# A graph network on one core: long products in the first layer, the carry product behind the first maxima in the second

### What does this kernel compute?

```python
def layer0(x, e8, ...):                      # 6250 nodes, 200000 edges, 16 channels
    m = einsum('ei,ej,ijh->eh', x[col], e8, W_msg_tp) * norm
    m = silu(m) @ W_msg_lin * norm_lin
    agg = segment_sum(m, row, 6250)
    ...
def layer1(x, e16, ...):
    w_m = (e16 @ W_msg + b_msg).reshape(E, 16, -1)
    w_a = (e16 @ W_attn + b_attn).reshape(E, 16, -1)
    h = x[src][:, :, None]
    e1, e2 = w_m * h, w_a * h
    ex = exp(e2 - segment_max(e2, dst)[dst])
    attn = ex / segment_sum(ex, dst)[dst]
    return segment_sum(e1 * attn, dst).sum(axis=1)
x = layernorm(x + layer0(...)); x = layernorm(x + layer1(...))
```

### Which lines change?

In the first layer the product of `z` is one instruction over both groups, the three bf16 parts lie in one tile `sall`, and the three products into `stt` are one, after the fourth one-hot row. In the second layer VectorE makes the carry product after the next tile's first maxima instead of ahead of the products of the tile. It waits for `b_copied_out` in place of `b_summed`. TensorE turns the next tile but one at the head of its round, and does the gap's second matmul behind the sums 4 and 5. ScalarE copies `et` and masks two slots ahead of the refill of `ps`, two more behind it, and the last four behind the correction.

```diff
@@ -511,9 +511,7 @@
             z = tsb("z", [LANES, 2, J, D, DE])
             msg = tsb("msg", [LANES, 2, J, D])
             sact = tsb("sact", [LANES, 2, J, D])
-            s1 = tsb("s1", [LANES, 2, J, D], BF16)
-            s2 = tsb("s2", [LANES, 2, J, D], BF16)
-            s3 = tsb("s3", [LANES, 2, J, D], BF16)
+            sall = tsb("sall", [LANES, 2, 3, J, D], BF16)
             res = tsb("res", [LANES, 2, J, D])
             ohl = tsb("ohl", [LANES, 2, J, LO], BF16)
             stt = tsb("stt", [LANES, 2, 3, J, LO, D], BF16)
@@ -730,11 +728,10 @@
                     h = c % 2
 
                     v.wait_ge(gathered[c], 16 * (G + 1) * (t + 1))
-                    for g in range(G):
-                        these = slice(g * G4, (g + 1) * G4)
-                        v.tensor_tensor(z[:, h, these, :, :],
-                                        bg[:, c, g, :].rearrange("p (h j) -> p h j", h=D).unsqueeze(1).to_broadcast([LANES, G4, D, DE]),
-                                        e8[:, c, these, :].unsqueeze(2).to_broadcast([LANES, G4, D, DE]), ALU.mult).then_inc(z_done, 1)
+                    v.tensor_tensor(z[:, h, :, :, :].rearrange("p (g s) h j -> p g s h j", g=G),
+                                    bg[:, c, :, :].rearrange("p g (h j) -> p g h j", h=D).unsqueeze(2).to_broadcast([LANES, G, G4, D, DE]),
+                                    e8[:, c, :, :].rearrange("p (g s) j -> p g s j", g=G).unsqueeze(3).to_broadcast([LANES, G, G4, D, DE]),
+                                    ALU.mult).then_inc(z_done, 2)
                     v.wait_ge(words_in[c], 16 * (t + 1))
                     v.wait_ge(meta_in[c], 16 * (t + 1))
                     hilo = hl[:, c, :, :].bitcast(F32)
@@ -750,7 +747,7 @@
 
                     v.wait_ge(used, k + 1)
                     v.wait_ge(act_done, 2 * k + 2)
-                    v.tensor_tensor(res[:, h, :, :], sact[:, h, :, :], s1[:, h, :, :], ALU.subtract).then_inc(res_done, 1)
+                    v.tensor_tensor(res[:, h, :, :], sact[:, h, :, :], sall[:, h, 0, :, :], ALU.subtract).then_inc(res_done, 1)
                     rest_of(k, c)
                     v.wait_ge(hi_done, k + 1)
                     for i in range(J):
@@ -758,21 +755,19 @@
                                         ALU.is_equal).then_inc(ohh_done, 1)
                         if i == 0:
                             v.wait_ge(res_done, k + 1)
-                            v.tensor_copy(s2[:, h, :, :], res[:, h, :, :]).then_inc(s2_done, 1)
+                            v.tensor_copy(sall[:, h, 1, :, :], res[:, h, :, :]).then_inc(s2_done, 1)
                         if i == 2:
                             v.wait_ge(s2_done, k + 1)
-                            v.tensor_tensor(s3[:, h, :, :], res[:, h, :, :], s2[:, h, :, :], ALU.subtract).then_inc(s3_done, 1)
+                            v.tensor_tensor(sall[:, h, 2, :, :], res[:, h, :, :], sall[:, h, 1, :, :], ALU.subtract).then_inc(s3_done, 1)
                             lowest_of(k, c)
                         if i == 1:
                             v.wait_ge(ohx_done, k + 1)
-                        if i in (3, 4, 5):
-                            part = (s1, s2, s3)[i - 3]
-                            if i == 5:
-                                v.wait_ge(s3_done, k + 1)
-                            v.tensor_tensor(stt[:, h, i - 3, :, :, :],
-                                            part[:, h, :, :].unsqueeze(2).to_broadcast([LANES, J, LO, D]),
-                                            ohx[:, h, :, :, :],
-                                            ALU.mult).then_inc(stt_done, 1)
+                        if i == 3:
+                            v.wait_ge(s3_done, k + 1)
+                            v.tensor_tensor(stt[:, h, :, :, :, :],
+                                            sall[:, h, :, :, :].unsqueeze(3).to_broadcast([LANES, 3, J, LO, D]),
+                                            ohx[:, h, :, :, :].unsqueeze(1).to_broadcast([LANES, 3, J, LO, D]),
+                                            ALU.mult).then_inc(stt_done, 3)
 
                 group_words()
                 messages(0, 0, 0)
@@ -814,7 +809,7 @@
                     act.copy(ohx[:, h, :, :, :], ohl[:, h, :, :].unsqueeze(3).to_broadcast([LANES, J, LO, D])).then_inc(ohx_done, 1)
                     act.wait_ge(msg_done, k + 1)
                     act.activation(sact[:, h, :, :], msg[:, h, :, :], ACT.Silu, scale=float((D * DE) ** -0.5)).then_inc(act_done, 1)
-                    act.activation(s1[:, h, :, :], msg[:, h, :, :], ACT.Silu, scale=float((D * DE) ** -0.5)).then_inc(act_done, 1)
+                    act.activation(sall[:, h, 0, :, :], msg[:, h, :, :], ACT.Silu, scale=float((D * DE) ** -0.5)).then_inc(act_done, 1)
                     middle(k, c)
 
                 with act.Fori(0, NT // B4) as t:
@@ -1128,20 +1123,22 @@
                             ins = act.activation(work[:, b % 4, 3, c, :, :].rearrange("p a o -> p (a o)"), pw[:, 3, 2 * D * c:2 * D * (c + 1)],
                                                  ACT.Identity, scale=xg[:, b % 4, 3, c:c + 1])
                         ins.then_inc(fourth_used, 1)
+                    if at := tile(t, q, 2):
+                        n, b, r = at
+                        act.wait_ge(turned, n + 1)
+
+                        wait(act, w_made, J * (n - 1))
+                        act.copy(et[:, b % 2, :, :], pt[0:KS, :, :]).then_inc(et_copied, 1)
+                    if ahead:
+                        mask_slots(ahead, 0, 2)
                     if last:
                         n, b, r = last
                         act.wait_ge(a_summed, n + 1)
                         wait(act, b_copied_out, n)
                         act.activation(ps[:, 1, :], ps[:, 0, :], ACT.Identity, scale=word(b, KEEP)).then_inc(b_filled, 1)
                         act.copy(state[:, b % 4, 2 * C:4 * C], ps[:, 0, :]).then_inc(a_copied, 1)
-                    if at := tile(t, q, 2):
-                        n, b, r = at
-                        act.wait_ge(turned, n + 1)
-
-                        wait(act, w_made, J * (n - 1))
-                        act.copy(et[:, b % 2, :, :], pt[0:KS, :, :]).then_inc(et_copied, 1)
                     if ahead:
-                        mask_slots(ahead, 0, 2)
+                        mask_slots(ahead, 2, H)
                     if now:
                         n, b, r = now
                         for half in (1, 0):
@@ -1151,13 +1148,10 @@
                         act.wait_ge(gap_done, n + 1)
                         act.activation(corr[:, b % 4, :], gap[:, :], ACT.Exp, bias=word(b, FORGET)).then_inc(corr_done, 1)
                     if ahead:
-                        mask_slots(ahead, 2, J)
+                        mask_slots(ahead, H, J)
                     if last:
                         n, b, r = last
-                        if isinstance(n, int) and n == NT - 1:
-                            act.wait_ge(b_summed, n + 1)
-                        else:
-                            act.wait_ge(carried, n + 2)
+                        act.wait_ge(b_summed, n + 1)
                         act.copy(state[:, b % 4, 4 * C:6 * C], ps[:, 1, :]).then_inc(b_copied_out, 1)
 
                 rounds(act, body, 2, 1)
@@ -1186,9 +1180,15 @@
                                          start=False, stop=i % G4 == G4 - 1, skip_group_check=True)
 
                     done, now, ahead, next_but_one = tile(t, q, -1), tile(t, q, 0), tile(t, q, 1), tile(t, q, 2)
+                    if next_but_one:
+                        n, b, r = next_but_one
+                        pe.wait_ge(tile_in[b], 32 * (r + 1))
+                        wait(pe, et_copied, n)
+                        for i in range(J):
+                            ins = pe.transpose(pt[0:KS, i, :], edge[:, b, i, 0:EW - 1].bitcast(BF16)[:, 0:KS], identb[:, :])
+                        ins.then_inc(turned, 1)
                     if now:
                         n, b, r = now
-                        wait(pe, carried, n)
                         wait(pe, corr_done, n)
                         wait(pe, chain, MS * (n - 1) + 4)
                         pe.matmul(gap[:, :], ident[:, :], state[:, (b - 1) % 4, C:2 * C], start=True, stop=False)
@@ -1200,26 +1200,19 @@
                                 pe.wait_ge(p_done, H * n + i // 2 + 1)
                             ins = total(done, i)
                         ins.then_inc(a_summed, 1)
-                    if next_but_one:
-                        n, b, r = next_but_one
-                        pe.wait_ge(tile_in[b], 32 * (r + 1))
-                        wait(pe, et_copied, n)
-                        for i in range(J):
-                            ins = pe.transpose(pt[0:KS, i, :], edge[:, b, i, 0:EW - 1].bitcast(BF16)[:, 0:KS], identb[:, :])
-                        ins.then_inc(turned, 1)
                     if ahead:
                         weigh(ahead, 4)
                         weigh(ahead, 5)
```

(21 more changed lines are left out.)

### What did one profiled run look like?

The page is one execution under the profiler, slowest core; times in us unless marked ns, Lnnn a source line. Parts: engine busy times, 40 slices in busy tenths (PEclk is TensorE's granted clock), DMA queues, the critical chain, the costliest instruction groups (busy, mean ns, idle before and its releaser), DMA issues. The chain is left out here.

```text
span 4881.3 us, 72871 instructions
## 1 busy us (share of the span) xinstructions
PE 4140.7 (85%) x18349; PEld 2089.4 (43%) x18349; DVE 4599.8 (94%) x8106; ACT 3093.9 (63%) x8097; POOL 3561.7 (73%) x2969
## 2 busy tenths in 40 slices
PE   2299999999999999788888888888888888888870
PEld 2155555555555555433333333333333333333330
DVE  3599999999999999699999999999999999999987
ACT  1133333333333333188888888888888888888874
POOL 6587766666676665288888888888888888888855
PEclk6699999999999999699999999999999999999995
DMA  6422222222222222023323322333233323332324
GB/s 220 91 57 56 56 56 56 56 56 56 56 55 56 56 56 53 22 82 88 86 83 87 88 86 82 88 88 86 81 88 88 86 81 88 87 88 81 88 82 118
DMA packets 291418, 380.08 MB, mean 78 GB/s; under 512 B 127096, under 2 KB 216257, under 8 KB 290624
## 3 DMA queue, kind: packets, MB, share of 16 engines
q1 hardware_dynamic: 193117, 273.24, 16.6%
q0 software_dynamic: 97728, 86.25, 10.6%
q10 hardware_dynamic: 416, 19.20, 1.2%
HBM read 155.72 MB, written 241.80 MB: 81 GB/s over the span
## 5 line engine op out<-in xcount | busy, mean ns | idle before, releaser
L1100 POOL DMA_INDIRECT xg<-x1tab,edge x1712 | 2151.2, 1257 | 523.4 <-issue 515.4
L845 PE MATMUL pagg<-ohh,stt 128*128 128x512 bf16 x5136 | 1725.8, 379 | 33.7 <-DVE ohh L757 29.1
L1185 PE MATMUL ps<-work,ident 128*128 128x512 f32 x3424 | 1593.5, 598 | 90.9 <-DVE work L1300 90.0
L846 PE MATMUL pagg<-ohh,stt 128*128 128x270 bf16 x5136 | 1433.1, 279 | 0.0
L1185 PEld LDWEIGHTS ps<-work,ident 128*128 128x128 f32 x3424 | 632.9, 190 | 730.1 <-issue 631.7
L1248 DVE TENSOR_TENSOR work<-pw,xg 128x1024 f32<-128x1024 f32 x856 | 909.1, 1083 | 15.2 <-DMA xg<-x1tab,edge 14.7
L845 PEld LDWEIGHTS pagg<-ohh,stt 128*128 128x128 bf16 x5136 | 503.2, 98 | 703.2 <-DVE ohh L757 83.1
L634 POOL DMA_INDIRECT bg<-btab,mt x428 | 550.6, 1286 | 339.1 <-DMA mt<-meta 266.5
L801 ACT CAST joined<-rest 128x256 bf16<-128x256 f32 x214 | 87.0, 407 | 1115.6 <-DVE rest L723 1115.6
L1118 ACT ACTIVATE work<-work,mt 128x256 f32<-128x256 f32 x1712 | 736.2, 514 | 0.0
L1128 ACT ACTIVATE work<-pw,xg 128x32 f32<-128x32 f32 x3424 | 631.7, 335 | 139.8 <-DMA xg<-x1tab,edge 97.0
(11 more groups left out here) (282 smaller groups left out, 4484.1 us busy)
## 6 DMA issues: line engine op xcount, KB each, us to landing
ssum<-state SPq DMA_DIRECT2D x214, 512.0 KB
smax<-state SPq DMA_DIRECT2D x214, 256.0 KB
etab<-joined SPq DMA_DIRECT2D x214, 204.0 KB, 1.9
edge<-etab SPq DMA_DIRECT2D x214, 204.0 KB, 2.4
xg<-x1tab,edge POOLq DMA_INDIRECT x1712
tab<-in_edge_attr_dram ACTq DMA_DIRECT2D x1, 12500.0 KB, 62.4
mt<-meta SPq DMA_DIRECT2D x428, 7.5 KB, 2.1
bg<-btab,mt POOLq DMA_INDIRECT x428
```

The source lines that it names most:

```text
L845: pe.matmul(pagg[:, 0, :], w, ohh[:, h, i, 0:CUT], start=False, stop=False, skip_group_check=True)
L846: ins = pe.matmul(pagg[:, 1, 0:HI - CUT], w, ohh[:, h, i, CUT:HI], start=False, stop=False, skip_group_check=True)
L1100: g.indirect_dma_start(xg[:, b % 4, i, :], None, x1tab, bass.IndirectOffsetOnAxis(ap=edge[:, b, i, EW - 1:EW], axis=0)).then_inc(x_in[b % ...
L1185: return pe.matmul(ps[:, i // G4, :], ident[:, :], work[:, b % 4, i, :, :, :].rearrange("p i a o -> p (i a o)"), start=False, stop=i % G4 ...
```

### How fast was the old version?

| | before |
|---|---|
| median of 3 runs | 4883.98 us |
| profiled execution, its own time | 4883.08 us |
| its span | 4881.3 us |
| TensorE matmul busy | 4140.7 us (85%) |
| VectorE busy | 4599.8 us (94%) |
| ScalarE busy | 3093.9 us (63%) |
| GpSimd busy | 3561.7 us (73%) |
| first layer, 171 tiles in 1400 us | 8.2 us per tile |
| second layer, 160 tiles in 2000 us | 12.5 us per tile |

### What was expected?

It took VectorE, nearly never idle in both layers, to bound the kernel up to where another engine takes over. 4884 - 36 (first layer) - 51 (second layer) = 4797 us, range 4760 to 4860.

### What happened to the run time?

Slower: a run takes 4.6% more time than it did.

| | before | after |
|---|---|---|
| median | 4885.51 us (8 runs) | 5110.76 us (8 runs) |
| ratio, 95% interval | | 1.0463 [1.0452, 1.0474] |
| profiled execution, its span | 4881.3 us | 5116.3 us |
| VectorE busy | 4599.8 us (94%) | 4525.4 us (88%) |
| GpSimd busy | 3561.7 us (73%) | 3922.9 us (77%) |

What follows compares the result with a forecast made beforehand.

Steps and rivals of the forecast that it cites:

- First layer: First layer: three fewer VectorE instructions save about 0.19 us per tile; TensorE limits next; 0.17 us counted, 36 us in all.
- Second layer, VectorE's gaps: Second layer: moving the carry product closes two VectorE gaps, with some instruction overlap won back, up to 0.39 us per tile.
- the sums, which now start about 0.9 us later: Second layer: sums start about 0.9 us later behind the carry, which the other engines' new order should just absorb.
- Second layer, the gathers: Second layer: gathers fill the layer and stretch, VectorE waits for rows again; 0.24 us per tile kept, 51 us in all.
- The rival that it named: Second layer: longer circle of carry, sums, refill, copy, or starved gathers, stretches tiles to 12.9 us; 4929 us, chance 0.09.

### Why was the prediction wrong?

It said 4797 us, 36 us won in the first layer and 51 us in the second; measured were 5110.8 us.

**First layer: right.** It took the fixed part of an instruction, 0.14 us with half of it hidden, times three instructions fewer (0.21 us by these terms, where it wrote 0.19), and capped it by TensorE's idle 0.19 us per tile. With this part alone the kernel took 4851.0 us, 34 us less than before. A tile takes 8.00 us instead of 8.20; TensorE shows no idle time there from 400 to 1800 us and is the limit of this layer.

**Second layer, VectorE's gaps: right as a mechanism, and worthless.** The wait of 0.18 us ahead of the carry product and the gap of 0.12 us ahead of the second maxima did close; a VectorE tile without other waits went from 12.52 to 12.12 us, the whole of the 0.39 us that was counted. The prediction also took it that the sums, which now start about 0.9 us later, would be absorbed. They start 7.70 us behind the start of the subtractions instead of 6.77 us, and the tiles of 12.12 us show that this is absorbed as long as the gathers come.

**Second layer, the gathers: the step that failed.** The prediction saw that GpSimd's gathers, with their issue gaps, filled the whole layer and stretched beside VectorE's products and subtractions, and then took it that a small wait of VectorE would bring them back into step, and kept 0.24 us of the 0.39. It carried the old amount of stretching over to the new order. In fact the stretching depends on where VectorE's instructions with two SBUF operands stand, on the pauses between them, and on when a gather starts against them. A gather takes 0.94 us when undisturbed and 0.30 us pass to the next, so 8 need 9.9 us of a tile, and what holds them up may come to 2.6 us in a tile of 12.5. In the tiles of 12.1 us, 91 of 144, only 6 or 7 gathers got through; one at 3006 us was held to 3.05 us by products and first maxima in a row. What was missing was made up in 48 tiles of 16 to 18 us, and the average tile took 13.85 us. That is **the main cause of the outcome**: in the shortened round GpSimd can't deliver 8 gathers per tile, its mean gather grew from 1257 to 1416 ns (273 us over 1712 gathers), and the second layer's part of the change costs 260 us. Two pairs of runs show that it is cause and not sign. With 6 of 8 gathers left, the changed kernel took 4803.2 us instead of 5110.8, while the same cut in the kernel before won nothing (4903.8 beside 4885). And a VectorE reduction of 0.33 us added to each tile took the changed kernel down to 4955.2 us where it split the products from the maxima (no gather took 2.6 us or more any longer), and up to 5175.1 us where it stood behind the carry product.

A sum agrees with this but doesn't prove it. Take 4885 us, subtract 34 for the first layer, add what the gathers' busy and idle time has gained over before: with VectorE's order of before put back 4885 - 34 + 135 = 4986 (measured 4987.3), with the reduction ahead of the maxima 4960 (4955.2), behind the carry 5173 (5175.1), for the changed kernel 5124 (5110.8). The sum must come out so in any kernel in which GpSimd goes from gather to gather through the whole layer, whoever sets the pace.

**Which part of the reorder does it.** With VectorE's old order (and ScalarE's last copy behind the carry product, as it had been) but otherwise the new ones of TensorE and ScalarE the kernel took 4987.3 us, so VectorE's order accounts for 123 us and 136 remain without it. There VectorE's unhindered tile is 12.25 us and mostly holds 7 gathers. Products and first maxima stand there as before the change, but a gather that meets them is held to 2.40 us instead of 1.47. It seems, then, that the shorter round by itself, 0.27 us less through the others' new orders, costs the gathers their place. This half is read from the trace and not shown by a run of its own; which of TensorE's and ScalarE's new orders it comes from was not tried.

**The rival that it named** had starved gathers or a longer circle stretch the tile to 12.9 us, 4929 us. The first of the two is what happened, with 13.85 us per tile, so its size was far too small, and 9 in 100 was too little for it. The arithmetic was at hand: 8 gathers and their holds added to 12.52 us, exactly a tile, and a tile shortened by 0.4 us couldn't contain them unless the holds shrank, for which the prediction gave no reason.

**What a starved tile costs beyond the wait.** The shortage is paid in lumps. Around 3022 us VectorE waits 2.20 us for rows, ScalarE 4.27 us ahead of the fourth slot's products; since ScalarE's refill of `ps` stands behind these, TensorE waits 3.43 us for it; its granted clock falls to 0.66 on average between 3030 and 3035 us (the levels are 1.2 and 2.4 GHz), where the next four matmuls of the sums take 2.76 us instead of 1.88 us, and VectorE waits once more, 2.27 us, for edge weights. The clock is not needed for a loss: with the reduction ahead of the maxima it is 1.00 from 2600 to 4600 us, and the tile still takes 13.0 us. What the clock adds to the changed kernel (0.94 over that stretch) was not separated.

**Left open.** A gather is sometimes let in between two back-to-back instructions with two SBUF operands and sometimes not: the gather begun 0.19 us into the products of 3006.25 was held through the maxima (3.05 us), the one begun 0.10 us into those of 3018.47 only to the end of the products (1.94 us). In the kernel before, one begun 0.56 us into the products got in behind them (1.47 us); with VectorE's old order put back, one begun 0.83 us into them was held through the maxima (2.40 us). What decides that, the runs don't show. It was not tried either whether a place can be found for the carry product that keeps both the 12.1 us and the gathers.

### What carries over to other kernels?

When GpSimd issues gathers one after another beside a busy VectorE, treat it as a second engine with a budget: gathers per tile times their undisturbed time and gap, plus what each run of VectorE instructions with two SBUF operands can hold them. An engine that never waits may be at its limit or merely be stretched to fit; taking a quarter of its work away tells the two apart, since in the kernel before this gave 4.8 us of idle time per tile and no gain in the total (4903.8 us beside 4885), while the changed kernel, whose GpSimd waited as little, won 308 us by it. Removing VectorE's last pauses can cost more than it wins if they were another engine's openings, and an instruction with one SBUF input, placed between two long ones, may be worth more than the time it takes.

### What did the runs show of the hardware?

- A gather held up by VectorE was held across several instructions in a row: 3.05 us over three in the changed kernel and 4.49 us over four in the changed kernel with 6 of 8 gathers, beside 0.94 us undisturbed. In both cases it ended 0.81 us behind the last of these instructions.
- VectorE instructions with one operand in PSUM (edge products) did not hold the gather beside them, which took 0.94 us (3005.19 in the changed kernel).
- In the first layer two gathers of a tile became longer with the change, that of `hl` from 944 to 1333 ns on average and the second one of `e` from 943 to 1282 ns, while that of `bg` became shorter (1293 to 1182 ns). It didn't show in the time, as TensorE had no idle time there; whether the long product is the reason was not tested.
